# The last add of a bilinear sampling moved from VectorE into PSUM

### Which function is being tuned?

```
# x is (8, 256, 128, 128) f32; G = 4 offset groups of 64 channels
# layer 0, on the group norm of x
offsets = conv2d(gn(x), offset_w, offset_b, 1)          # 3x3
mod     = 1.0 + tanh(conv2d(gn(x), mod_w, mod_b, 1))    # 3x3
v       = conv2d(gn(x), kv_w, kv_b, 0)[:, C:]           # 1x1
# bilinear sampling of v at each pixel's own place
s = (g(x0, y0, w00) + g(x1, y0, w01) + g(x0, y1, w10) + g(x1, y1, w11)) * mod
x = x + conv2d(s, out_w, out_b, 0)                      # 1x1
# layer 1: x = x + ZCA whitening of gn(x), from a 16-channel covariance over all 8 images
```

### What was edited?

`samp` gets a second plane. The two adds of a half block no longer write back into `patch` but into `samp`, left corners into plane 0 and right corners into plane 1; the third instruction and its semaphore go. The wait for `psT_free`, which guards `samp`, now stands ahead of these two adds. TensorE makes the last sum: in place of one transpose it does two matmuls with the identity as the moving operand, the second accumulated on the first in PSUM, so 16 a block instead of 8.

```diff
-        samp = [sb(f"samp{j}", [P, ROWS, C]) for j in range(2)]
+        samp = [sb(f"samp{j}", [P, 2, ROWS, C]) for j in range(2)]
...
                 eng.wait_ge(weighted, half)
-                for t in range(0, NH, NH // 2):
-                    near = mine[:, t:t + NH // 2, :]
-                    total = eng.tensor_tensor(near[:, :, 0:ENT], near[:, :, 0:ENT],
-                                              near[:, :, ENT:PATCH], ALU.add)
-                total.then_inc(halved, 1)
-                eng.wait_ge(halved, half)
                 if h == 0:
                     eng.wait_ge(psT_free[CC - 1], (b * PAIRS + i) * 4 + 2 * j + SAMP_FREE - 3)
-                eng.tensor_tensor(samp[j][:, 2 * h:2 * h + 2, :].rearrange("p r (g e) -> p (r g) e", g=G),
-                                  mine[:, :, 0:CG], mine[:, :, CG:ENT], ALU.add)\
-                   .then_inc(sampled[j][h], 1)
+                for t in range(0, NH, G):
+                    near = mine[:, t:t + G, :]
+                    left_right = samp[j][:, :, 2 * h + t // G, :].rearrange("p k (g e) -> p g k e", g=G)
+                    total = eng.tensor_tensor(
+                        left_right, near[:, :, 0:ENT].rearrange("p g (k e) -> p g k e", k=2),
+                        near[:, :, ENT:PATCH].rearrange("p g (k e) -> p g k e", k=2), ALU.add)
+                total.then_inc(sampled[j][h], 1)
...
                     for r in range(ROWS):
-                        mm = eng.transpose(psT[c][:, r * W:(r + 1) * W],
-                                           samp[j][:, r, c * P:(c + 1) * P], ident[:, :])
+                        for k in range(2):
+                            mm = eng.matmul(psT[c][:, r * W:(r + 1) * W],
+                                            samp[j][:, k, r, c * P:(c + 1) * P], ident[:, :],
+                                            start=(k == 0), stop=(k == 1))
                     mm.then_inc(psT_full[c], 1)
```

More of the change, by code:

```diff
@@ L164, in deform_zca_kernel @@
         got = [[sem(f"got{n}{h}") for h in range(2)] for n in range(RING)]
-        halved = sem("halved")
         edge = sem("edge")
```

### What did one profiled run look like?

One profiled execution on the slowest core, in us unless ns is written; L12 is line 12 of the kernel. 1 busy time (PEld: TensorE's weight loads), 2 busy tenths in 40 slices (PEclk: granted clock), 3 DMA queues, 4 the chain that ended last, 5 costly groups with the idle time before them and its releaser, 6 DMA issues.

```text
span 6323.3 us, 75171 instructions
## 1 busy us (share of the span) xinstructions
PE 4466.4 (71%) x17916; PEld 2824.6 (45%) x17916; DVE 4406.6 (70%) x10421; ACT 1134.0 (18%) x2715; POOL 4018.4 (64%) x4115
## 2 busy tenths in 40 slices
PE   4877777777687768786877677777776444458777
PEld 2545444454455445454544454545444333343232
DVE  6777777777687768776877777777676555555555
ACT  1222222222122212221222122222222111100000
POOL 0077777777777777777777777777777777720000
PEclk9988888888888889887988888878889776679999
DMA  7987777877788778776877687777776544439999
GB/s 253 297 278 255 257 242 249 261 259 253 234 270 261 251 231 281 252 255 210 292 257 255 223 272 256 255 237 244 229 227 222 158 155 152 151 117 391 421 421 412
DMA packets 1069696, 1612.59 MB, mean 255 GB/s; under 512 B 92080, under 2 KB 617008, under 8 KB 1067568
## 3 DMA queue, kind: packets, MB, share of 16 engines
q1 hardware_dynamic: 240176, 537.77, 25.9%
q0 software_dynamic: 196608, 537.13, 25.6%
q10 hardware_dynamic: 632832, 536.91, 24.7%
HBM read 1074.58 MB, written 536.87 MB: 255 GB/s over the span
## 4 chain that ended last, share of the span: by engine, by line
POOL 55%; issue 20%; DMA 10%; DVE 6%; PE 5%; ACTq 1%; POOLq 0%; ACT 0%; DVEq 0%; SPq 0%
POOL patch L841 55%; DMA out_dram<-vring 5%; DMA vring<-x 3%; DVE patch L571 2%; DMA v<-vring 2%; PE psA L942 1%; DVE patch L576 1%; ACTq L1123 1%; PE psT L1097 1%; DVE bst L409 1%; PE psG L1008 0%; DVE vring L787 0%; PE psO L980 0%; DVE vring L475 0%; DMA patch<-v,index_now 0%
## 5 line engine op out<-in xcount | busy, mean ns | idle before, releaser
L841 POOL DMA_INDIRECT patch<-v,index_now x4096 | 4012.5, 980 | 1566.6 <-issue 1540.5
L942 PE MATMUL psA<-wB,xa_mem 128*128 128x364 f32 x3824 | 1667.4, 587 | 832.6 <-DVE taps L487 822.7
L571 DVE TENSOR_TENSOR patch<-patch,weight 128x512 f32<-128x512 f32 x2048 | 1284.6, 688 | 930.2 <-DMA patch<-v,index_now 929.4
L942 PEld LDWEIGHTS psA<-wB,xa_mem 128*128 128x128 f32 x3824 | 860.5, 238 | 1485.4 <-DVE taps L487 986.2
L980 PE MATMUL psO<-sampT,wO_sb 128*128 128x512 f32 x2048 | 924.1, 594 | 7.1 <-ACT sampT L1132 6.4
L994 PE MATMUL psT<-ident,xr 128*128 128x128 f32 x2048 | 346.4, 325 | 675.5 <-DVE xr L591 667.1
L576 DVE TENSOR_TENSOR patch<-patch 128x512 f32<-128x512 f32 x1024 | 661.9, 688 | 17.7
L994 PEld LDWEIGHTS psT<-ident,xr 128*128 128x128 f32 x2048 | 294.9, 171 | 844.4 <-DVE xr L591 507.3
L1117 ACT ACTIVATE vring<-vring 128x256 f32<-128x256 f32 x768 | 297.9, 408 | 1827.0 <-DVE vring L475 1826.8
L980 PEld LDWEIGHTS psO<-sampT,wO_sb 128*128 128x128 f32 x2048 | 370.1, 191 | 377.6 <-issue 375.5
L1008 PE MATMUL psG<-x1T 128*128 128x129 f32 x4096 | 525.7, 284 | 7.0 <-ACT x1T L1149 7.0
(11 more groups left out here) (195 smaller groups left out, 2810.6 us busy)
## 6 DMA issues: line engine op xcount, KB each, us to landing
v<-vring ACTq DMA_DIRECT2D x256, 1024.0 KB, 6.4
xa_mem<-x_dram SPq DMA_DIRECT2D x256, 512.0 KB, 4.9
xr<-x_dram SPq DMA_DIRECT2D x256, 512.0 KB, 4.0
x<-xr ACTq DMA_DIRECT2D x256, 512.0 KB, 3.7
xs_mem<-x_dram SPq DMA_DIRECT2D x224, 512.0 KB, 4.3
patch<-v,index_now POOLq DMA_INDIRECT x4096
patch<-x SPq DMA_DIRECT2D x64, 1024.0 KB, 12.1
out_dram<-patch ACTq DMA_DIRECT2D x64, 1024.0 KB, 19.8
```

The lines of the kernel that those rows point to most:

```text
L571: times = eng.tensor_tensor(part, part, w4, ALU.mult)
L841: eng.indirect_dma_start(out=patch[n][:, t, :], out_offset=None, in_=v2_flat[k], in_offset=bass.IndirectOffsetOnAxis(ap=index_now[n][:, t: ...
L942: mm = eng.matmul(conv_bank[wide][r][:, 0:NA], xa[j][:, c, r * W:(r + 1) * W], wB[:, c, :], start=(c == 0), stop=(c == CC - 1))
```

### What were the times without the change?

| | before |
|---|---|
| measured, median of 3 | 6322.9 us (6322.13 to 6330.21) |
| the profiled execution's own time | 6325.05 us |
| its span | 6323.3 us |
| PE busy | 4466.4 us (71%) |
| VectorE (DVE) busy | 4406.6 us (70%) |
| ScalarE (ACT) busy | 1134.0 us (18%) |
| GpSimd (POOL) busy | 4018.4 us (64%) |
| DMA | 255 GB/s over the span |
| VectorE, the add into `samp` (line 582) | 512 x 692 ns = 354.1 us |
| TensorE, the transposes of `samp` (line 970) | 2048 x 299 ns = 306.2 us |

### Faster or slower?

New time over old: 0.9957, so close to no change.

The kernel after takes 6294.5 us (median of 8 runs, 6292.36 to 6301.57) against 6322.17 us before in the same comparison: a ratio of 0.9957, 95% interval 0.9946 to 0.9968.

A forecast was written before the change was run, and what follows sets the result against it. GpSimd was taken to bound the sampling. With 7 to 14 us at image boundaries, at most 10 us from gathers and under 2 us in the tail, it took 10 us off: 6313 us, 8 times in 10 between 6298 and 6327.

The forecast's parts named there:

- 354 us less on VectorE and more on TensorE are worth nothing inside an image: Inside images: 512 fewer VectorE adds, 354 us, and some 270 us more TensorE work lie off the path, worth nothing.
- capped by the 26.1 us waited: At image ends: the gain is never more than the 26.1 us GpSimd waits for index copies.
- 1 to 2 us a boundary, 7 to 14 us in all: Where images end: 3 us of adds gone against 1.8 us more transposes, 1 to 2 us over seven boundaries.
- The add's own part: At each image end: some five VectorE adds of 0.6 us go, saving 3 us.
- The subtraction: At each image end: one group of 8 transposes becomes 16 on TensorE, costing 1.8 us.
- the sum: At image ends: adds saved, 3 us, against TensorE's extra 1.8 us; 7 to 14 us over seven boundaries.
- The price on TensorE: Sampling on TensorE: 2048 more matmuls at 0.13 us each in a packed group, some 270 us.
- The lengthening of gathers: Gathers beside VectorE's two-SBUF-operand work: two times 0.02 us a block saved, 10 us at most.
- moved to the next operation: Inside images: part of the at most 10 us of gather stretching may move to the next operation.
- The other side: Adds meet more gathers, or TensorE's turn delays the boundary: 15 us, 6338 us; slower by over 0.2%: 0.07.

The follow-up runs named there:

- VectorE's part alone: Kernel after, but TensorE does only the 8 transposes of plane 0 as before, leaving plane 1 out of the sum: 6302.0 us, ratio 0.9969.
- TensorE's part alone: Kernel before with each transpose of samp replaced by two accumulated identity matmuls on the same operand, VectorE keeping three adds: 6326.3 us, ratio 1.0010.

### Why was the prediction wrong?

- **The main cause.** The gain comes from VectorE's missing add in the few blocks where one image ends and the next begins. There GpSimd, which bounds the kernel, waited 26.1 us in all for index copies that came late behind VectorE's backlog; after the change it waits 4.6 us, which is no more than its usual 0.30 us between two gathers. With the add put back in only the last and the first pair of blocks of each image, an eighth of all adds, the kernel took 6315.6 us (ratio to before 0.9994) and the waits were 16.8 us; with it put back in all other blocks it took 6305.3 us (0.9971) and they were 1.8 us.
- **That 354 us less on VectorE and more on TensorE are worth nothing inside an image: right for the step from before to after, with one reservation.** Gathers start 1.25 us apart in both kernels where none is lengthened, and VectorE's waiting for them grew from 929.4 to 1345.0 us. But with the add put back only inside the images the gathers took 8.2 us more than after the change (4018.9 against 4010.7 us), so up to a third of the gain may hang on its absence there.
- **That the gain would lie at the ends of images and be capped by the 26.1 us waited: right.** The waits gave 21.5 us and the short pauses between gathers, five of which were long only behind a wait, 3.6 us. Of the 26.1 us, 4.8 us were 16 usual pauses and not to be had; with those five long pauses, 25.4 us were.
- **The step that failed: 1 to 2 us a boundary, 7 to 14 us in all.** It took five adds of 0.6 us, 3 us, and subtracted 1.8 us for TensorE's longer turn. What counts is how fast ScalarE's copies of gather indices, one a block and each made only when VectorE has freed a buffer, follow one another there. Measured at the five ends with waits, the copy four blocks behind the second of the last pair came 6.9 to 10.2 us sooner after it (84.9 to 88.0 in place of 93.8 to 95.1 us). The add's own part was put a little low: with VectorE's part alone it came 2.7 to 5.1 us sooner. The subtraction was wrong: with TensorE's part alone it came not 1.8 us later but between 0.7 us later and 1.6 us sooner, as the longer turn also moved the loads behind the stores. The waits at these ends had been 2.3 to 7.2 us each, so a saving of this size took all of them away, and the term had to be put near its cap.
- **What the sum did not hold: ScalarE's queue.** At each end two stores of v stood behind loads on the other queue and took 6.5 to 7.9 us to issue; after the change the stores go first and take under 2 us. The longer turn delays the loads by 2.7 us and the missing add brings the stores forward by 1.4 us, so this order is the work of both. With that order alone changed in the kernel before, by holding the loads back, the kernel took 6300.7 us (ratio 0.9967), the waits fell to 3.0 us and the index copy four blocks on came 3.7 to 5.0 us sooner behind the first. So the relief of the queue would be nearly enough by itself. It is not enough beside the third add and the longer turn: with TensorE's part alone the stores too issued in 2.2 to 2.9 us and the kernel took 6326.3 us (1.0010). As an estimate from the means over the five ends, the add alone (3.8 us) and the order alone (4.2 us) make up 8.0 of the 9.1 us. With VectorE's part alone the kernel took 6302.0 us (0.9969, interval 0.9956 to 0.9981, overlapping the 0.9946 to 0.9968 of the change), so the rest of the gain is small; whether the order or the higher clock gives it was not settled.
- **The price on TensorE was too low.** 2048 more matmuls at 0.13 us, 270 us, were put in; the group grew by 706 us. A matmul with f32 operands is two records of 0.12 us and a transpose one of 0.13 us. At the image's end the turn grew by 3.5 us (1.97 to 5.45 us), not 1.8 us. It cost little, since TensorE's part alone moved the time by only 0.1%. "TensorE: Matmul & The Clock Gate" of the Trainium skill, under Terms, gives the transpose mode as four times faster for FP32. Here a transpose took 0.13 us and one plain matmul 0.23 us, a factor of 1.8, and the measurement decides.
- **The lengthening of gathers: right in size, at most 10 us, and 1.8 us measured.** It also moved to the next operation, as was allowed for: in the timelines the gathers of 0.97 to 1.10 us fell from 794 to 599, and those over 1.1 us rose from 319 to 346. A gather beside VectorE's multiplies still takes 1.21 us in place of 0.95 us. The "GPSIMD Engine Reference" of the Trainium skill, under Key points, says that GpSimd and VectorE contend for SBUF where a VectorE instruction has two SBUF inputs. The trace agrees on average, though not for every gather: one of 0.94 us ran mostly beside such adds.
- **The other side did not come.** The rival had the adds meet more gathers, or the longer turn delay the boundary, for 6338 us. In one execution each, gathers took 10.2 us more than before with TensorE's part alone, 6.4 us more with the add kept inside images and 2.7 us more with it kept everywhere, each time with the third add beside the longer turn. Without the third add they took no more than before, and the boundary was not delayed.

### What carries over to other kernels?

Where an engine that bounds the loop almost never waits, list its few waits one by one, place them in time and take their sum as the cap. Where each wait is shorter than what the change saves there, the likely gain is near that cap, as here. A slower engine's longer step is not always to be subtracted: look at what order of transfers it changes. An engine with slack inside the loop can have none for the first blocks behind a drain, so price a saving there and not by its busy time. Before pricing an operation that is new to a kernel, look at how many passes an instruction of the same kind and type has in the profile: a transpose is no measure of a matmul.

### What did the runs show of the hardware?

- Two DMA issues on ScalarE's queue took 7.94 us when they came behind or among four issues on SyncE's queue within 2.9 us, 4.15 us behind one such issue, 3.08 us when they came first, and 1.8 us when they came first with a pause of 0.6 us between them. "DMA: Bandwidth & Descriptors" of the Trainium skill, under Queues, rings and completion order, says that the two queues lie on the same 16 DMA engines and that neither has a descriptor generator of its own. The trace agrees as far as it goes: the issues took longer the more of them stood on the other queue just ahead.
- The granted clock rose from 0.853 to 0.903 when 8 transposes a block became 16 matmuls and nothing else changed, and the kernel was no faster. At an image's end, behind 1.57 us of idling and 8 transposes, the 32 passes took 5.45 us, with a clock of 0.50 (1.2 GHz) over the first 2.4 us; inside the image they took 3.73 us at 1.00 (2.4 GHz).
- How long a gather takes depends on the VectorE instruction beside which it begins. In the kernel before, between 400 and 5200 us, gathers begun under the multiplies lasted 1.05 us in the mean (896), under the third add 1.02 us (120), under the two other adds 0.99 us (456), beside an idle VectorE 0.95 us (1162), and beside an add with one input in PSUM, into xr, 0.95 us (233).
- With the third add in place, GpSimd's gathers took 4022.7 us in place of 4012.5 us when only TensorE's turn was changed, and 4015.2 us with nearly the same work. The median gather took 949 ns in the first case and 946 ns in the second. Why is open.
